# Second matrix product of a mixture of experts, taken once per token after the two picked rows are added

**Profiler page.** How to read it: one execution, slowest core, us unless ns; L and a number is a source line. 1 busy time by engine, 2 the same in 40 slices (tenths; PEclk the granted TensorE clock), 3 DMA queues, 4 the chain that set the end, 5 groups by cost and what they waited for, 6 DMA issues and landing times. The chain is left out here.

```text
span 1028.0 us, 21144 instructions
## 1 busy us (share of the span) xinstructions
PE 778.2 (76%) x5619; PEld 662.2 (64%) x5620; DVE 612.7 (60%) x1207; ACT 408.7 (40%) x844; POOL 412.2 (40%) x862
## 2 busy tenths in 40 slices
PE   2656796669666966697669401699999999999993
PEld 2545585558555755575557301688888888888883
DVE  4534564457445744574445199667777767767763
ACT  2234453345333533353336160543343344334331
POOL 6111331233123312331122384156666666666662
PEclk9678988898889888898889855599999999999998
DMA  5556634673467346744661590023333333333332
GB/s 126 70 78 73 102 77 82 84 112 67 80 84 112 67 77 86 110 69 75 83 84 46 202 360 5 17 43 52 57 57 52 57 54 55 52 57 52 57 53 26
DMA packets 60068, 81.01 MB, mean 79 GB/s; under 512 B 10880, under 2 KB 43296, under 8 KB 59904
## 3 DMA queue, kind: packets, MB, share of 16 engines
q1 hardware_dynamic: 46400, 61.67, 32.8%
q0 software_dynamic: 13632, 18.91, 11.9%
HBM read 37.01 MB, written 17.83 MB: 53 GB/s over the span
## 5 line engine op out<-in xcount | busy, mean ns | idle before, releaser
L581 DVE TENSOR_REDUCE neg_max<-scores 128x2 f32<-128x512 f32 x256 | 174.1, 688 | 240.6 <-PE scores L406 238.7
L483 ACT ACTIVATE probs<-scoresT 128x512 f32<-128x512 f32 x256 | 147.5, 592 | 245.2 <-PE scoresT L417 243.9
L406 PE MATMUL scores<-k_stack,q_stack 128*128 128x256 f32 x512 | 125.6, 332 | 147.4 <-DMA q_stack<-zeros 111.1
L406 PEld LDWEIGHTS scores<-k_stack,q_stack 128*128 128x128 f32 x512 | 89.7, 217 | 182.6 <-issue 170.9
L1048 POOL DMA_INDIRECT out_rows<-y,to_rows x71 | 115.1, 1621 | 78.3 <-POOL to_rows L1041 29.9
L683 POOL TENSOR_TENSOR norm<-mv,eps 128x2 f32<-128x2 f32 x32 | 6.2, 195 | 332.5 <-DVE mv L552 331.8
L417 PE MATMUL scoresT<-q_stack,k_stack 128*128 128x256 f32 x512 | 123.9, 328 | 0.5 <-ACT probs L483 0.5
L1150 DVE TENSOR_TENSOR gate_in<-hb_ps,b_all 128x512 f32<-128x512 f32 x71 | 49.1, 692 | 88.8 <-PE hb_ps L1066 88.0
L1115 ACT ACTIVATE y<-y_biased,weight 128x256 f32<-128x256 f32 x71 | 36.1, 509 | 163.1 <-DVE y_biased L1141 139.5
L1031 POOL DMA_INDIRECT rows<-token_rows,from_rows x71 | 73.4, 1034 | 58.7 <-POOL from_rows L1027 58.7
L417 PEld LDWEIGHTS scoresT<-q_stack,k_stack 128*128 128x128 f32 x512 | 88.6, 215 | 4.5 <-issue 0.7
(11 more groups left out here) (177 smaller groups left out, 1936.6 us busy)
## 6 DMA issues: line engine op xcount, KB each, us to landing
k_stack<-k_hi SPq DMA_DIRECT2D x32, 256.0 KB, 6.1
q_stack<-q_hi SPq DMA_DIRECT2D x32, 256.0 KB, 10.5
w_raw<-in_W1T SPq DMA_DIRECT2D x8, 1024.0 KB, 8.5
x_rows<-in_x SPq DMA_DIRECT2D x16, 256.0 KB, 8.7
ctxT<-in_ctxT SPq DMA_DIRECT2D x16, 256.0 KB, 2.8
k_stack<-k_lo SPq DMA_DIRECT2D x16, 256.0 KB, 6.0
q_stack<-q_lo SPq DMA_DIRECT2D x16, 256.0 KB, 12.2
x_again<-in_x SPq DMA_DIRECT2D x16, 256.0 KB, 2.9
```

The source lines that it names most:

```text
L406: last = nc.tensor.matmul(mx[:, h % 2, t * TOK:(t + 1) * TOK], qs[par][:, h, t * P:(t + 1) * P], ks[par][:, h, :], start=True, stop=True)
L483: nc.scalar.activation(probs[:, h % 8, :], st[:, h % 2, :], ACT.Exp).then_inc(s["exp_done"], 1)
L581: nc.vector.tensor_reduce(neg_max[:, :, h:h + 1], mx[:, h % 2, :].rearrange("p (t k) -> p t k", t=QT), AX.X, ALU.max, negate=True).then_in ...
```

**Old kernel.**

| what | value |
|---|---|
| time, median of 3 | 1029.17 us (1029.16 to 1029.20) |
| span of the profiled execution | 1028.0 us |
| PE busy | 778.2 us (76%) |
| PE weight load busy | 662.2 us (64%) |
| DVE busy | 612.7 us (60%) |
| ACT busy | 408.7 us (40%) |
| POOL busy | 412.2 us (40%) |
| HBM read, written | 37.01 MB, 17.83 MB |

**Computes.**

```
gate_scores = softmax(x @ Wg.T); topk_val, topk_idx = top_k(gate_scores, 2)
topk_val = topk_val / (topk_val.sum(-1) + EPS)
comb = (one_hot(topk_idx, E) * topk_val[..., None]).sum(-2)
out = zeros_like(x)
for e in range(E):                                  # E = 8
    h = einsum('btd,hd->bth', x, W1[e]) + b1[e]     # 256 -> 2 * 512
    a, b = split(h, 2, axis=-1)
    g = a * sigmoid(b)
    eo = einsum('bth,dh->btd', g, Wo) + bo          # 512 -> 256, the same Wo and bo for every expert
    out = out + eo * comb[..., e:e+1]
x = x + out                                         # x before the norm
```

**Change tried.** The expert stage stops after g. There g is multiplied by the slot's weight as it is formed, and its 128 rows of 512 floats are scattered, without an add, to a DRAM table `hidden` at row (pick x 4096 + token); padded slots go to rows behind. Each (token, pick) has a row of its own, so scatters are not serialized, and two may be under way. A new stage of 32 token tiles reads both rows of each token, adds them on GpSimd, transposes the sum, and multiplies it by the second matrix once. The residual x2 now goes to a table of its own and is read back here; the bias is multiplied by the sum of the two weights. The loops are unrolled, and the indirect DMAs take their indices straight from a column of the index tables, without the small GpSimd copy. The routing stage makes the new scatter indices with a few more operations on 128x72 elements.

```diff
 def expert_program(nc, io, keep, ctx):
...
     def _(pool):
-        def gather(t, par):
+        def gather(t):
             past(pool, s["xT_filled"], t - 2)
             past(pool, s["weight_saved"], t - 2)
-            rows_there(pool, t - 2, par)
-            nc.gpsimd.tensor_copy(from_rows[par][:], keep["gather_idx"][:, bass.ds(t, 1)]
-                                  ).then_inc(s["from_rows_set"], 1)
-            past(pool, s["from_rows_set"], t)
-            pool.sem_inc(s["gathers_begun"], 1)
             nc.gpsimd.indirect_dma_start(
-                out=rows[par][:], out_offset=None, in_=io["rows"],
-                in_offset=bass.IndirectOffsetOnAxis(ap=from_rows[par][:], axis=0)
-            ).then_inc(gathered[par], 16)
...
-                at_least(pool, s["scattered"], t - 3, 16, 16)
-                pool.sem_inc(s["scatters_begun"], 1)
-                nc.gpsimd.indirect_dma_start(
-                    out=io["out"], in_=y[par][:], in_offset=None, compute_op=ALU.add,
-                    out_offset=bass.IndirectOffsetOnAxis(ap=to_rows[par][:], axis=0)
-                ).then_inc(s["scattered"], 16)
...
+                out=rows[t % 2][:], out_offset=None, in_=io["rows"],
+                in_offset=bass.IndirectOffsetOnAxis(ap=keep["gather_idx"][:, t:t + 1], axis=0)
+            ).then_inc(gathered[t % 2], 16)
+
+        gather(0)
+        gather(1)
+        for t in TILES:
+            if t + 2 < SLOT_TILES:
+                gather(t + 2)
+            past(pool, s["g_done"], t)
+            nc.gpsimd.indirect_dma_start(
+                out=io["hidden"], in_=g[t % 2][:], in_offset=None,
+                out_offset=bass.IndirectOffsetOnAxis(ap=keep["scatter_idx"][:, t:t + 1], axis=0)
+            ).then_inc(scattered[t % 2], 16)
...
+        transpose_x(0)
+        for t in TILES:
+            e = expert_of(pe, t)
+            past(pe, s["xT_lo_done"], t)
+            past(pe, s["gate_in_done"], t - 2)
+            first_product(t, e, 1, hb_ps[:, t % 2, :], "hb_filled")
+            if t + 1 < SLOT_TILES:
+                transpose_x(t + 1)
+            past(pe, s["up_done"], t - 2)
+            first_product(t, e, 0, ha_ps[:, t % 2, :], "ha_filled")
...
+            past(dve, s["up_done"], t)
+            past(dve, s["sig_done"], t)
+            past(dve, s["weight_saved"], t)
+            landed(dve, scattered, t - 2)
+            nc.vector.scalar_tensor_tensor(out=g[t % 2][:], in0=up[:], scalar=weight[:, t:t + 1], in1=sig[:],
+                                           op0=ALU.mult, op1=ALU.mult).then_inc(s["g_done"], 1)
+
+
+def combine_program(nc, io, keep, ctx):
...
+    RING = 3
...
+    hidden_dram = io["hidden"][0:2 * TOKENS, :].rearrange("(k t p) h -> t p k h", k=2, p=P)
...
+    @block.sync
+    def _(sp):
+        for t in range(NT + 2):
+            if t < NT:
+                past(sp, s["added"], t - RING)
+                sp.dma_start(pair[t % RING][:], hidden_dram[t]).then_inc(pair_in[t % RING], 16)
+                past(sp, s["base_done"], t - RING)
+                sp.dma_start(x2[t % RING][:], x2_dram[t]).then_inc(x2_in[t % RING], 16)
+            if t >= 2:
+                past(sp, s["y_done"], t - 2)
+                sp.dma_start(out_dram[t - 2], y[t % 2][:]).then_inc(stored[t % 2], 16)
...
+    @block.gpsimd
+    def _(pool):
+        for t in TILES:
+            landed(pool, pair_in, t)
+            past(pool, s["gT_filled"], t - 2)
+            nc.gpsimd.tensor_tensor(hidden[t % 2][:], pair[t % RING][:, 0, :], pair[t % RING][:, 1, :],
+                                    ALU.add).then_inc(s["added"], 1)
+
+    @block.tensor
+    def _(pe):
+        def transpose_hidden(t):
+            past(pe, s["added"], t)
+            past(pe, s["gT_lo_done"], t - 2)
+            for c in range(HC):
+                last = nc.tensor.transpose(gT_ps[:, t % 2, c * P:(c + 1) * P],
+                                           hidden[t % 2][:, c * P:(c + 1) * P], ident[:])
+            last.then_inc(s["gT_filled"], 1)
+
+        transpose_hidden(0)
+        for t in TILES:
+            if t + 1 < NT:
+                transpose_hidden(t + 1)
+            past(pe, s["gT_hi_done"], t)
+            past(pe, s["y_done"], t - 2)
+            out = y_ps[:, t % 2, 0:D]
+            for c in range(HC):
+                nc.tensor.matmul(out, gT_hi[:, c, :], wo_hi[:, c, :], start=(c == 0), stop=False)
+                nc.tensor.matmul(out, gT_hi[:, c, :], wo_lo[:, c, :], start=False, stop=False)
+            past(pe, s["gT_lo_done"], t)
+            for c in range(HC):
+                last = nc.tensor.matmul(out, gT_lo[:, c, :], wo_hi[:, c, :], start=False, stop=(c == HC - 1))
+            last.then_inc(s["y_filled"], 1)
+
+    @block.scalar
+    def _(act):
+        for t in TILES:
+            past(act, s["gT_filled"], t)
+            past(act, s["y_filled"], t - 1)
+            nc.scalar.activation(gT_hi[:].rearrange("p c t -> p (c t)"), gT_ps[:, t % 2, :], ACT.Copy
+                                 ).then_inc(s["gT_hi_done"], 1)
+
+    @block.vector
+    def _(dve):
+        for t in TILES:
+            landed(dve, x2_in, t)
+            past(dve, s["y_done"], t - 1)
+            nc.vector.scalar_tensor_tensor(out=base[:], in0=bo2[:], scalar=keep["weight_sum"][:, t:t + 1],
+                                           in1=x2[t % RING][:], op0=ALU.mult, op1=ALU.add
+                                           ).then_inc(s["base_done"], 1)
+            past(dve, s["gT_hi_done"], t)
+            past(dve, s["y_filled"], t - 1)
+            nc.vector.tensor_tensor(gT_lo[:].rearrange("p c t -> p (c t)"), gT_ps[:, t % 2, :],
+                                    gT_hi[:].rearrange("p c t -> p (c t)").bitcast(F32),
+                                    ALU.subtract).then_inc(s["gT_lo_done"], 1)
+            past(dve, s["base_done"], t)
+            past(dve, s["y_filled"], t)
+            landed(dve, stored, t - 2)
+            nc.vector.tensor_tensor(y[t % 2][:], y_ps[:, t % 2, 0:D], base[:], ALU.add
+                                    ).then_inc(s["y_done"], 1)
```

More of the change, by code:

```diff
@@ L154, in attention_program @@
     ctx_dram = io["ctxT"].rearrange("b (c p) t -> b p c t", p=P)
-    out_dram = io["out"][0:TOKENS, :].rearrange("(b t p) d -> b p t d", p=P, t=QT)
+    x2_dram = io["x2"].rearrange("(b t p) d -> b p t d", p=P, t=QT)
     xn2_dram = io["rows"][:, 0:D].rearrange("(b t p) d -> b p t d", p=P, t=QT)
@@ L242, in iteration @@
                 at_least(sp, s["x2_done"], i - 2, 1, 1)
-                sp.dma_start(out_dram[i - 2], x2[:]).then_inc(s["x2_stored"], 16)
+                sp.dma_start(x2_dram[i - 2], x2[:]).then_inc(s["x2_stored"], 16)
             if active(i):
@@ L759, in routing_program @@
     token_hot = sb("token_hot", [P, RING, GROUP, SLOT_COLS], F32R)
-    slot_token, is_pad = (sb(n, [P, SLOT_COLS]) for n in ("slot_token", "is_pad"))
+    slot_token, is_pad, second = (sb(n, [P, SLOT_COLS]) for n in ("slot_token", "is_pad", "second"))
     owner = sb("owner", [P, SLOT_COLS, E - 1])
@@ L805, in _ @@
             nc.scalar.activation(token_hot[:, group % RING, n, :], tile_hot[:, group % RING, n, :], ACT.Copy,
-                                 scale=put["token"][:, c % NT:c % NT + 1]).then_inc(s["token_hot_ready"], 1)
+                                 scale=put["token"][:, c:c + 1]).then_inc(s["token_hot_ready"], 1)
     @block.gpsimd
@@ L880, in _ @@
         then(tt(col["w2"][:], col["v2"][:], col["inv"][:], ALU.mult))
+        then(tt(keep["weight_sum"][:], col["w1"][:], col["w2"][:], ALU.add))
         then(tt(comb[:], top1[:], by_token(col["w1"][:]), ALU.mult))
@@ L927, in _ @@
         then(nc.vector.tensor_copy(slot_token[:], slot_ps[:, 0:SLOT_COLS]))
+        then(ts(second[:], slot_token[:], 0.0, float(TOKENS), ALU.is_lt, ALU.mult))
         then(ts(is_pad[:], slot_token[:], 0.0, None, ALU.is_equal))
-        then(ts(is_pad[:], is_pad[:], put["spare_row"], None, ALU.mult))
+        then(tt(is_pad[:], is_pad[:], put["spare_row"], ALU.mult))
+        then(tt(second[:], second[:], is_pad[:], ALU.add))
+        then(ts(is_pad[:], slot_token[:], -1.0, None, ALU.mult))
+        then(tt(slot_token[:], slot_token[:], is_pad[:], ALU.max))
         then(ts(slot_token[:], slot_token[:], -1.0, None, ALU.add))
-        then(tt(is_pad[:], is_pad[:], slot_token[:], ALU.add))
-        then(nc.vector.tensor_copy(scatter_idx[:], is_pad[:]))
+        then(tt(second[:], second[:], slot_token[:], ALU.add))
+        then(nc.vector.tensor_copy(scatter_idx[:], second[:]))
         then(ts(slot_token[:], slot_token[:], 0.0, None, ALU.max))
@@ L940 @@
 for _name, _n in (("falling", EXPERTS), ("below", EXPERTS * EXPERTS), ("tile_starts", NT),
-                  ("numbers", P), ("token", NT), ("spare_row", 1)):
+                  ("numbers", P), ("token", 2 * NT), ("spare_row", SLOT_COLS)):
     CONST_COLS[_name] = (_at, _at + _n)
@@ L956, in constants @@
         lane + P * np.arange(NT) + 1,
-        lane + TOKENS + 1,
```

(214 more changed lines are left out.)

**After the run.** Slower: a run takes 10.3% more time than it did.

| | before | after |
|---|---|---|
| time, median | 1029.16 us (1027.96 to 1029.20, 4 runs) | 1135.24 us (1129.95 to 1137.61, 4 runs) |
| ratio | | 1.103, 95% interval 1.100 to 1.106 |
| span of the profiled execution | 1028.0 us | 1133.6 us |
| PE busy | 778.2 us | 769.3 us |
| first gather to start of last scatter | 660.9 to 1019.8: 358.9 us | 661.8 to 964.65: 302.8 us |

The change is slower by 106 us. The two rows on the stages explain it: the slot tiles took 56 us less, the part behind the last scatter 161 us more, together 105 us of the 105.6 us by which the spans differ.

A forecast was written before the change was run, and what follows sets the result against it. The prediction took TensorE to bound the expert stage before and POOL after. From 1029 us it took 85 us off the slot tiles and added 117 us for the new stage: 1061, predicted as 1060 us, range 1004 to 1094.

The forecast's parts named there:

- the new stage, 117 us forecast: New stage of 32 token tiles: 32 x 3.2 = 102 us, plus some 15 us to land scatters, fill and drain.
- 2.7 us a tile for the chain over the single buffers: New stage: result, bias and split on VectorE, last four matmuls, 0.7 us of handoffs, one behind the other: 2.7 us.
- 3.2 with the load: New stage: pair load queued behind the store of the tile two earlier raises the tile from 2.7 to about 3.2 us.
- its estimate of 4 us for the load: New stage: the 512 KB pair load takes 4 us, estimated from 2.8 us for 256 KB.
- 102 forecast: New stage: 32 token tiles at 3.2 us each make 102 us.
- the 15 forecast: New stage: some 15 us to land the scatters, fill and drain, added to the 102 us of tiles.
- 85 us forecast as gained: Expert stage: 71 tiles at 3.8 us make 270 us, about 85 us less than the 364 us with tail before.
- the idle of 0.83 us ahead of an indirect DMA: Expert stage, POOL: 0.83 us of idle counted ahead of both gather and scatter, still there without the two copies.
- 3.7 to 4.3 us a tile: Expert stage, POOL: 0.83 + 1.0 for the gather and 0.83 + 1.0 to 1.6 for the scatter.
- That 3.8 us: Expert stage: tile time taken from POOL's 3.7 to 4.3 us, giving 71 x 3.8 = 270 us.
- the prediction's own tile times: Expert stage: some 4.85 us a slot tile before the change, 3.8 us after it.
- The rival that the prediction named: Expert stage: idle goes with the copies, TensorE and VectorE bind at 3.1 us, ending near 1010 us; faster had 0.28.

**Why the prediction was wrong.**

The forecast was slower, 1060 us with a range of 1004 to 1094. The direction was right, the size was not: 1135.24 us lies 41 us above the range, and the loss was 106 us instead of 31.

**The main cause of the measured outcome.** The new stage of 32 token tiles cost 161 us more than what followed the last scatter before, and the slot tiles gave back only 56 us. What paces the stage is a wait, not work: in the one queue of loads and stores, the store of tile t-2 stands ahead of the load of pair t+1, so the load waits for y of tile t-2; and TensorE takes the transposes of tile t+1 ahead of the second product of tile t, so y of tile t waits for that load. Load, add, transposes, second product and y make a ring of 9.8 us that advances two tiles, 4.9 us a tile. With the store two tiles further back in the queue the kernel took 1066.94 us, 68 us less; with only the order on TensorE changed (product first, then the next transposes) the ring spans three tiles, and it took 1082.94 us.

**The term that was mis-sized most: the new stage, 117 us forecast, about 161 measured.** The prediction took 2.7 us a tile for the chain over the single buffers, and 3.2 with the load "held back behind the store of the tile two earlier in the same queue". It named the right wait, and its estimate of 4 us for the load was good: 4.2 us measured. The step that failed is the 3.2 us that it took for this wait, for which it gives no working; the ring set 4.9. A ring of 9.8 us makes some 3.3 us a tile only if it advances three tiles. TensorE's order makes it two: y of tile t, not of tile t+1, waits for the load of pair t+1. With the product put first the ring spans three tiles, and a tile took 3.4 us. The 2.7 us without the queue's wait is close to what the later store measured, 2.7 us.

**The clock** took a part that was not in the sum. Behind the 3.2 to 4.4 us in which TensorE stood still in each turn, its matmuls mostly ran at the lower of its two levels. The last four matmuls of the first tile of a turn took 1.0 us or more in 14 of 16 turns, and 0.63 and 0.69 us in the other two. From the start of the add to y the turn with 0.63 us took 3.47 us, the 14 others that were timed from one y to the next 4.3 to 5.4, 4.9 on average. That is some 1.5 us a turn and 23 us over 16 turns, an estimate, since only one turn ran at the upper level throughout. By it 16 turns at the upper level would be some 133 us against 102 forecast: the count of tiles in a turn costs about 31 us, the clock about 23, and landing, fill and drain took some 10 less than the 15 forecast, which makes up the 44 us. The clock is no second cause: with the later store alone its grant in the stage rose from 0.75 to 0.97. The Trainium skill, page "Perfetto Trace Analysis", section "Matmul Optimizations", says that matmuls should run back to back in batches because power is scaled by utilization; the trace agrees in direction, with these two clocks.

**The expert stage: 85 us forecast as gained, 56 measured, and for another reason.** The prediction held POOL to be the next bound, since it took the idle of 0.83 us ahead of an indirect DMA for part of that DMA, and summed 3.7 to 4.3 us a tile. That step was wrong: in the changed kernel a gather follows a scatter after 0.30 us and the scatter takes 0.99 us, some 2.6 us for both with as much ahead of the scatter. The tile took 4.26 us all the same (302.8 / 71), because the gather of tile t+2 stood on POOL behind the scatter of tile t-1, which waits for g. It then needs 2.8 us to land, and the transposes waited 49.6 us for it between 690 and 950 us. With the gather issued one tile earlier, and nothing else changed, the kernel took 1075.04 us, 60 us less, a tile took 3.4 us, and TensorE was busy for 188 of 190 us. That 3.8 us lay near 4.26 us is luck. The 85 us also don't follow from the prediction's own tile times: 71 x (4.85 - 3.8) is 75.

**The rival that the prediction named** (the idle goes with the copies, TensorE and VectorE bind at 3.1 us, the time ends near 1010 us) was right that POOL doesn't bind, but it too missed the order of issue. With both edits, the store two tiles further back and the gather one tile earlier, the kernel took 1007.74 us, ratio 0.980 to the kernel before (0.978 to 0.981). So the whole change, the second product once per token with the unrolled loops and without the small copies, is worth some 21 us; the two orders of issue cost 128 us on top. What the unrolling and the copies are worth by themselves was not tried.

The Trainium skill, page "DMA: Bandwidth & Descriptors", section "Anatomy of one DMA — SWDGE (gpsimd) path", says that a DMA issued from GpSimd has a fixed cost of about 2 us, mostly until its completion is confirmed, beside its bytes. By its rate the 132 KB of a gather would add 0.3 us, an estimate; measured were 2.8 us from issue to landing, some 0.5 us more than that and the fixed cost. POOL's instruction took 0.97 us of the 2.8. The page "Perfetto Trace Analysis", section "DMA Optimizations", says that it may make sense to give loads one engine and stores another, above all where there are loops; the later store shows what the shared queue cost, but stores on a queue of their own were not tried.

**What to carry to other kernels.**

When loads and stores share an in-order queue, or gathers and scatters one engine, write down for each load which earlier result it stands behind, follow it through every engine's program order back to that result, and count by how many tiles one turn advances: the latency of the turn over that count is the tile time, and an extra tile of lag needs no extra buffer if the buffer is already free. A product moved out of a full loop gives back its TensorE time only if the new loop's inputs are issued early enough. Price a new stage from its longest ring, and not from the sum of its busy times.

**What was not expected of the hardware.**

The idle ahead of a gather is not a fixed cost of the indirect DMA. In the changed kernel, where the gather's buffer had long been free, the gather stood 0.30 us behind the scatter. With the gather one tile earlier it mostly stood 0.56 to 0.61 us behind it, with no small copy and no semaphore increment on GpSimd; there 63 of the 67 gathers after the first four began 0.77 to 0.80 us after VectorE's copy of the weight, which they wait for, had ended. In the kernel before, the gather began 0.83 us after the small copy that it waits for. So in these runs the idle goes by when the last thing that a gather waits for has ended, some 0.8 us earlier. A scatter began 0.28 us after its g; why the two differ was not tried.

The scatter of 128 rows of 2 KB without an add took 0.99 us of POOL, the one of 1 KB rows with an add 1.6 us; the count of rows is the same, so twice the bytes don't make it dearer on POOL.
